# Layer 1's eight experts on 15 tiles of 128 tokens sorted by expert, in place of all experts on all tokens

**Profiler page.** The page is one execution under the profiler, slowest core; times in us unless marked ns, Lnnn a source line. Parts: engine busy times, 40 slices in busy tenths (PEclk is TensorE's granted clock), DMA queues, the critical chain, the costliest instruction groups (busy, mean ns, idle before and its releaser), DMA issues. The chain is left out here.

```text
span 1150.6 us, 15643 instructions
## 1 busy us (share of the span) xinstructions
PE 949.3 (83%) x5673; PEld 649.8 (56%) x5673; DVE 581.6 (51%) x1264; ACT 439.1 (38%) x769; POOL 223.4 (19%) x258
## 2 busy tenths in 40 slices
PE   6885799759947459999777968998699988879998
PEld 4673345349935236777537832233366676747776
DVE  4885446265377553111765857775264448631111
ACT  2341445433323013334352414776332233333443
POOL 0552301000053030000373534001000013320110
PEclk9995979869969759999997976999899989978999
DMA  7004410215410000110000051400001010000111
GB/s 305 1 33 106 127 31 23 111 73 160 138 33 0 1 0 19 38 37 19 1 1 1 2 133 36 116 22 2 0 29 41 27 38 1 1 1 19 37 37 37
DMA packets 30159, 52.72 MB, mean 46 GB/s; under 512 B 3152, under 2 KB 22800, under 8 KB 29712
## 3 DMA queue, kind: packets, MB, share of 16 engines
q1 hardware_dynamic: 29584, 50.83, 14.7%
q0 software_dynamic: 512, 1.05, 0.4%
HBM read 43.81 MB, written 7.86 MB: 45 GB/s over the span
## 5 line engine op out<-in xcount | busy, mean ns | idle before, releaser
L2334 PE MATMUL psum<-xT_all,wexp 128*128 128x512 f32 x400 | 184.9, 607 | 1.2 <-issue 0.7
L1502 DVE TENSOR_REDUCE arena<-psum 128x2 f32<-128x1024 f32 (+3 forms) x128 | 127.1, 1020 | 78.8 <-PE psum L2111 49.1
L1031 ACT ACTIVATE arena<-psum 128x512 f32<-128x512 f32 (+3 forms) x256 | 115.9, 516 | 85.1 <-PE psum L2124 47.4
L2334 PEld LDWEIGHTS psum<-xT_all,wexp 128*128 128x128 f32 x400 | 74.6, 196 | 78.9 <-issue 73.9
L732 POOL TENSOR_TENSOR rstd<-var,held 128x8 f32<-128x8 f32 (+3 forms) x22 | 46.1, 2116 | 375.1 <-DVE var L1257 362.2
L2349 PEld LDWEIGHTS psum<-wexp,arena 128*128 128x128 f32 x800 | 95.9, 195 | 15.0 <-issue 14.8
L2108 PE MATMUL psum<-arena 72*128 72x512 bf16 (+3 forms) x256 | 82.7, 395 | 25.1 <-DMA arena<-parts_q 12.3
L2036 PE MATMUL psum<-values_out_all,arena 128*128 128x128 f32 x560 | 77.0, 285 | 26.7 <-ACT arena L995 26.7
L2349 PE MATMUL psum<-wexp,arena 128*128 128x128 f32 x800 | 96.2, 278 | 0.0
L807 POOL TENSOR_TENSOR arena<-arena,small 128x616 f32<-128x616 f32 x56 | 67.9, 1215 | 124.9 <-DVE small L1434 124.6
L1781 DVE SCALAR_TENSOR_TENSOR x_res<-psum,arena,x_res 128x128 f32<-128x128 f32 x136 | 38.4, 344 | 101.9 <-PE psum L2349 101.7
(11 more groups left out here) (289 smaller groups left out, 1488.1 us busy)
## 6 DMA issues: line engine op xcount, KB each, us to landing
wexp<-experts SPq DMA_DIRECT2D x24, 514.0 KB, 3.7
parts_k<-wexp SPq DMA_DIRECT2D x12, 384.0 KB, 2.9
arena<-parts_k SPq DMA_DIRECT2D x48, 96.0 KB
arena<-parts_q SPq DMA_DIRECT2D x48, 96.0 KB
arena<-experts SPq DMA_DIRECT2D x8, 514.0 KB, 3.6
arena<-rows SPq DMA_DIRECT2D x8, 512.0 KB, 8.1
wexp<-experts SPq DMA_DIRECT2D x9, 384.0 KB, 3.2
held<-packed SPq DMA_DIRECT2D x1, 2375.0 KB, 15.6
```

The costliest lines, as they stand in the source:

```text
L1031: act.activation(p_self[:, n % 2, kt % 2, j, lo:S], bank(t_bank("keys", c, k), lo, S), ACT.Exp, scale=DS ** -0.5).then_inc(ut_ok, 1)
L1502: dve.tensor_reduce(top[:, x % 2, qt, j:j + 2], src, AX_X, ALU.max, negate=True).then_inc(us_ok, 1)
L2334: mm(bank(c, 0, BANK), wexp[:, side, c * P:(c + 1) * P], xT_all[:, b * S:(b + 1) * S], start=True, stop=True).then_inc(h_ps, 1)
```

**Starting point.**

- median of three runs: 1155.62 us (1153.92 to 1157.77)
- profiled execution, first to last instruction (the only time recorded for it): 1150.6 us
- mean granted TensorE clock: 0.900 of full speed
- TensorE matmul busy: 949.3 us, 83%
- VectorE busy: 581.6 us, 51%
- ScalarE busy: 439.1 us, 38%
- GpSimd busy: 223.4 us, 19%
- TensorE busy, 455 to 545 us (inside layer 1's experts): 90.00 of 90.00 us, clock 1.00
- VectorE busy in the same stretch: 15.91 us
- ScalarE busy in the same stretch: 36.69 us
- TensorE busy, 260 to 300 us (inside layer 0's experts): 40.00 of 40.00 us, clock 1.00

**Reference program.**

```python
def _moe(x, Wg, W1, b1, W2, b2):
    S, B, _ = x.shape
    xf = x.reshape(S * B, D)
    logits = xf @ Wg.T
    idx = jnp.argmax(logits, axis=-1)
    out = jnp.zeros_like(xf)
    for e in range(E):
        m = (idx == e)[:, None].astype(xf.dtype)
        h = jax.nn.relu(xf @ W1[e] + b1[e])
        out = out + m * (h @ W2[e] + b2[e])
    return out.reshape(S, B, D)
```

**Patch.** The 1024 tokens are sorted by expert into tiles of 128, each expert beginning a new tile, which takes at most 1024 / 128 + 8 - 1 = 15 tiles. VectorE and TensorE count the places (`places1`); a token's row number goes to `slot_i`, a tile's expert to `tile_e`. SyncE reads each tile's expert number from SBUF and loads its weights into one of four buffers. Each of the 15 tiles is picked with eight products by a matrix of ones and noughts, goes through the two layers, and is stored to HBM; GpSimd gathers the answers by token with eight indirect DMAs, and VectorE adds them to `r_res`. The products by the biases and the turning of the gates stand ahead of the first pick, and the centring of layer 2's weights stands behind the second tile. Unused tiles are computed too, with expert 7. The semaphore counts of the later layers are shifted.

```diff
+TILES1 = B * S // P + 8 - 1
...
+def queue_constants():
+
+    e = np.arange(8)
+    wide = lambda v: np.broadcast_to(np.asarray(v, np.float32).reshape(1, -1), (P, np.size(v)))
+    return {
+        "r_steps": wide(P * e),
+        "r_ahead": wide(P * (e[None, :] < e[:, None])),
+        "r_within": wide(e[None, :] <= e[:, None]),
+        "r_tile": wide(np.arange(16)),
     }
 
...
+        tile_e = sb("tile_e", [P, 16], I32)
...
+        AFTER0, HELD0, STORED0, BACK0 = E0, 2 + E0, 16 * (1 + E0 // 4), 16 * 4
         GROUPS, TICKS, LEAD = 4 * B, 8 * 4 * B, 12
         ROWS = 72
-        KB = [2 * n for n in np.cumsum([0, 0, 8, 9, 8]).tolist()]
-        HB = [0, 0, 64, 64, 128]
+        KB = [2 * n for n in np.cumsum([0, 0, 0, 9, 8]).tolist()]
+        HB = [0, 0, 0, 0, 64]
         HPB = [4 * n for n in KB]
-        WB = [[0, 0], [0, 0], [4, 4], [9, 8]]
+        WB = [[0, 0], [0, 0], [0, 0], [5, 4]]
...
-            for l in range(1, 4):
+            def queues1():
+
+                def weights(j):
+                    e = sp.value_load(tile_e[0:1, j:j + 1], min_val=0, max_val=7)
+                    src = experts[1].rearrange("e p n -> p e n")[:, bass.ds(e, 1), :]
+                    sp.dma_start(W0[j % 4].unsqueeze(1), src).then_inc(w0_in[j % 4], 16)
+
+                sp.wait_ge(tiles_ok, 1)
+                for j in range(4):
+                    weights(j)
+                for j in range(TILES1):
+                    if j + 4 < TILES1:
+                        sp.wait_ge(d_O, AFTER0 + j + 1)
+                        weights(j + 4)
+                    sp.wait_ge(d_y, HELD0 + j + 1)
+                    sp.dma_start(answers[j * P:(j + 1) * P, :], D["y"][:, j % 4 * P:(j % 4 + 1) * P]).then_inc(d_stored[j % 4], 16)
+
+            queues1()
+            for l in range(2, 4):
...
+            def queues1():
+
+                pool.wait_ge(slots_ok, 2)
+                for side in range(4):
+                    pool.wait_ge(d_stored[side], STORED0 + 16 * len(range(side, TILES1, 4)))
+                for t in range(NT):
+                    pool.indirect_dma_start(D["back"][:, t * P:(t + 1) * P], None, answers,
+                                            bass.IndirectOffsetOnAxis(ap=slot_i[:, t:t + 1], axis=0)).then_inc(d_back[t // TB], 16)
...
+            def experts1():
+
+                turned_gates(1)
+                for j in range(TILES1):
+                    act.wait_ge(w0_in[j % 4], 16 * (E0 // 4 + j // 4 + 1))
+                    if j >= 2:
+                        act.wait_ge(d_O, AFTER0 + j - 1)
+                    act.wait_ge(d_H, AFTER0 + j + 1)
+                    for c in range(4):
+                        last = act.activation(D["h"][:, j % 2 * BANK + c * P:j % 2 * BANK + (c + 1) * P],
+                                              bank(2 + j % 2, c * P, (c + 1) * P), ACT.Relu,
+                                              bias=W0[j % 4][:, 1024 + c:1025 + c])
+                    last.then_inc(d_h, 1)
...
-                if l in (1, 3):
-                    dve.wait_ge(lg_ok, l // 2 + 1)
-                if l == 1:
-                    top_mask(ga, LG, 0, shape)
-                    dve.tensor_copy(G_, ga).then_inc(gate_ok, 1)
-                elif l == 3:
+                if l == 3:
+                    dve.wait_ge(lg_ok, 2)
...
+            def places1():
+                n, E_ = NT * 8, 8
+                shape = [P, NT, E_]
+                t3 = lambda v: v[:, 0:n].rearrange("p (t e) -> p t e", e=E_)
+                e8 = lambda v: v.rearrange("p (e k) -> p e k", k=8)
+                square = [P, 8, 8]
+                m, pre, ga = t3(M["m12"]), t3(M["pre"]), t3(M["ga"])
+                tiles_of, start = small[:, 0, 32:40], small[:, 0, 40:48]
+                ended = small[:, 1, 32:40]
+                dve.wait_ge(lg_ok, 1)
+                top_mask(m, t3(logits), 0, shape)
+                step.then(dve.memset(pre[:, 0, :], 0.0))
+                for t in range(1, NT):
+                    step.then(dve.tensor_tensor(pre[:, t, :], pre[:, t - 1, :], m[:, t - 1, :], ALU.add))
+                dve.tensor_tensor(M["tot"][:, 0:E_], pre[:, NT - 1, :], m[:, NT - 1, :], ALU.add).then_inc(g_m, 1)
+                dve.tensor_copy(gates[:, :, 0:E_], m).then_inc(gate_ok, 1)
+                dve.wait_ge(g_loc, 2)
+                step.then(dve.tensor_tensor(e8(M["mk"][:, 0:64]), bank(0, n, n + 8).unsqueeze(2).broadcast_to(square),
+                                            w("r_steps").unsqueeze(1).broadcast_to(square), ALU.is_gt))
+                step.then(dve.tensor_reduce(tiles_of, e8(M["mk"][:, 0:64]), AX_X, ALU.add))
+                each = tiles_of.unsqueeze(1).broadcast_to(square)
+                step.then(dve.tensor_tensor(e8(M["mk"][:, 64:128]), e8(w("r_ahead")), each, ALU.mult))
+                step.then(dve.tensor_reduce(start, e8(M["mk"][:, 64:128]), AX_X, ALU.add))
+                step.then(dve.tensor_tensor(ga, t3(bank(0, 0, n)), start.unsqueeze(1).broadcast_to(shape), ALU.add))
+                step.then(dve.tensor_tensor(ga, ga, m, ALU.mult))
+                step.then(dve.tensor_reduce(small[:, 0, 48:56], ga, AX_X, ALU.add))
+                dve.tensor_scalar(slot_i[:, 0:NT], small[:, 0, 48:56], 1.0, None, ALU.subtract).then_inc(slots_ok, 1)
+                step.then(dve.tensor_tensor(e8(M["mk"][:, 128:192]), e8(w("r_within")), each, ALU.mult))
+                step.then(dve.tensor_reduce(ended, e8(M["mk"][:, 128:192]), AX_X, ALU.add))
+                past = M["pre"][:, P:2 * P].rearrange("p (j e) -> p j e", e=8)
+                step.then(dve.tensor_tensor(past, ended.unsqueeze(1).broadcast_to([P, 16, 8]),
+                                            w("r_tile").unsqueeze(2).broadcast_to([P, 16, 8]), ALU.is_le))
+                step.then(dve.tensor_reduce(small[:, 1, 40:56], past, AX_X, ALU.add))
+                dve.tensor_scalar(tile_e[:, 0:16], small[:, 1, 40:56], 7.0, None, ALU.min).then_inc(tiles_ok, 1)
+
+            def experts1():
+
+                def features(j):
+                    dve.wait_ge(d_T, AFTER0 + j + 1)
+                    if j >= 2:
+                        dve.wait_ge(d_H, AFTER0 + j - 1)
+                    dve.tensor_copy(D["xe"][:, j % 2 * P:(j % 2 + 1) * P], bank(j % 2, 0, P)).then_inc(d_xe, 1)
+
+                def answer(j):
+                    dve.wait_ge(d_O, AFTER0 + j + 1)
+                    if j >= 4:
+                        dve.wait_ge(d_stored[j % 4], STORED0 + 16 * (j // 4))
+                    dve.tensor_copy(D["y"][:, j % 4 * P:(j % 4 + 1) * P], bank(4 + j % 2, 0, P)).then_inc(d_y, 1)
+
+                def selected(j):
+                    if j >= 2:
+                        dve.wait_ge(d_T, AFTER0 + j - 1)
+                    dve.scalar_tensor_tensor(chosen[j % 2].rearrange("p (t c) -> p t c", c=P),
+                                             w("places").unsqueeze(1).broadcast_to([P, NT, P]), float(P * j),
+                                             small[:, 0, 48:56].unsqueeze(2).broadcast_to([P, NT, P]),
+                                             ALU.add, ALU.is_equal).then_inc(d_hot, 1)
+
+                places1()
+                selected(0)
+                selected(1)
+                features(0)
+                selected(2)
+                features(1)
+                for j in range(TILES1):
+                    if j + 3 < TILES1:
+                        selected(j + 3)
+                    if j == 1:
+                        centre_weights()
+                    if j + 2 < TILES1:
+                        features(j + 2)
+                    answer(j)
+                add_biases(1)
+                for b in range(B):
+                    r_ = r_res[:, b * S:(b + 1) * S]
+                    dve.wait_ge(d_back[b], BACK0 + 16 * TB)
+                    step.then(dve.tensor_tensor(r_, r_, D["back"][:, b * S:(b + 1) * S], ALU.add))
...
-                        if l == 1:
-                            centre_weights()
...
+                elif l == 2:
+                    pe.wait_ge(d_y, HELD0 + TILES1)
+                    pe.wait_ge(b2_ok, 2)
...
+            def places1():
+                n = NT * 8
+                pe.wait_ge(g_m, 2)
+                mm(bank(0, n, n + 8), w("ones"), M["tot"][:, 0:8], start=True, stop=True)
+                mm(bank(0, 0, n), w("before"), M["m12"][:, 0:n], start=True, stop=True)
+                mm(bank(0, 0, n), w("ones"), M["pre"][:, 0:n], start=False, stop=True, skip_group_check=True).then_inc(g_loc, 1)
+
+            def experts1():
+
+                def queue(j):
+                    pe.wait_ge(d_hot, AFTER0 + j + 1)
+                    if j >= 2:
+                        pe.wait_ge(d_xe, HELD0 + j - 1)
+                    for t in range(NT):
+                        last = mm(bank(j % 2, 0, P), r_res[:, t * P:(t + 1) * P], chosen[j % 2][:, t * P:(t + 1) * P],
+                                  start=(t == 0), stop=(t == NT - 1))
```

(48 more changed lines are left out.)

**Predicted.** TensorE was taken to pace layer 1's expert stage; 10 us ahead, 2 us centring stall, 59 us tiles and 15 us tail make 86 us in place of 122, 36 us less: 1119 us predicted, between 1110 and 1129.

**After the run.** The kernel now needs 3.5% less time.

The changed kernel takes 1116.19 us (median of 4 runs, 1112.90 to 1117.62) against 1156.69 us of the kernel before: 0.9653 of its time, 95% interval 0.9627 to 0.9679. Run again beside the later experiments, it took 0.9642 (0.9610 to 0.9673). The forecast was 1119 us.

A forecast was written before the change was run, and what follows sets the result against it.

The forecast's parts named there:

- TensorE sets the pace of a sorted tile: Layer 1's expert stage: 15 sorted tiles at layer 0's mean of 3.95 us each, start and tail included, 59 us.
- The sorting ahead costs 10 us: Ahead of the picks: some 28 small VectorE operations, a TensorE round, turned gates and biases, together about 10 us.
- The loads hide behind the picks: Expert weights, requested once a tile's expert is known: the first tile's DMA takes 3.7 us, partly hidden behind two picks.
- The forecast's way to a slower kernel: Address reading, load and buffer wait run serially: 7 us a tile, 105 us for 15, kernel about 1166 us; slower 0.03.
- The centring stalls TensorE by 2 us: Centring layer 2's weights on VectorE after the first tiles may stall TensorE some 2 us.
- The tail costs 15 us: Behind the last tile: wait for the first gather, eight gathers, wait for use, and addition, 15 us, all exposed.
- The overlap of layer 2's preparation may give back a microsecond: Layer 2's preparation on TensorE can overlap the exposed tail, which may give back a microsecond.

**Why the prediction was right.**

The forecast was 1119 us (1110 to 1129) for a kernel that took 1156.69 us, and 1116.19 us were measured. The main cause is the one forecast: the expert stage of layer 1, in which TensorE had multiplied all 1024 tokens by all eight experts, fell from 122.0 us to 87.5 us, and everything outside it only from 1028.6 to 1028.3 us. Before, TensorE computed 8 tiles with 8 experts each, 64 pairs at 1.9 us with all that belongs to the stage; now it computes 15 sorted tiles, 3.57 us each with the pick where nothing disturbs them, and pays 26 us for the sorting ahead and the bringing back behind.

**TensorE sets the pace of a sorted tile.** Right. With three of the 15 tiles left out, the tiles took 10.71 us less, 3.57 us each. The forecast took 3.95 us, layer 0's mean with its start and tail, which suits a sum of 15 tiles with start and tail: 59 us and 2 us for the centring were forecast, 61.6 us measured from the first pick's product to the last copy. That it fits so closely is in part luck. Layer 0's 63.1 us begin at VectorE's first choice of tokens, at 247.41 us, and TensorE's first pick starts there at 248.69; counted as the 61.6 us are, its rows give 58 for 15 tiles. The 1.6 us by which 61.6 exceed 58 and 2 are about what the centring's stall took beyond its 2 us (3.8 us in all).

**The sorting ahead costs 10 us.** It took 11.4 us up to TensorE's first pick, 8.0 of them up to VectorE's first choice of tokens. Moving the turned gates and the bias products behind the last tile took 2.1 us off it, so about a fifth was no sorting at all; the forecast had counted that work in, without a price of its own.

**The loads hide behind the picks.** Right. With the experts' numbers fixed and the first loads asked for 8.8 us earlier, the stage was 87.6 us as against 87.5. The forecast's way to a slower kernel, loads that run one behind another at 7 us a tile, was of the right size, though no row stood behind its 7 us: with the weights asked for two tiles ahead instead of four, still into four buffers, a tile took 6.3 to 8.2 us and the kernel 1159.87 us, all the gain gone. What kept it away is the distance of four tiles; three were not tried.

**The centring stalls TensorE by 2 us.** Right, 2.1 us, but the step left out what follows. In five of eight profiles with this stall the granted clock then fell from 1.00 to 0.50, that is from 2.4 to 1.2 GHz, and the next tile took 1.6 us more. With the centring moved to where VectorE waited for TensorE anyway, the tiles were evenly 3.57 us apart and the stage 82.8 us. That the stall brings the fall on is likely, since none of four profiles without the stall has it, but not shown.

**The tail costs 15 us.** Right, 14.6 us. Two plain DMAs in place of the eight gathers made it 7.6 us, so half of it goes with GpSimd issuing eight gathers 1.25 us apart.

**The overlap of layer 2's preparation may give back a microsecond.** Right in size in the profiles: the rest of the kernel was 0.8 us shorter, and with the preparation held until the answers were back 2.3 us longer than that. The parts are larger than the forecast's one number. VectorE's norms wait for the preparation's first products, and with the overlap the products of layer 2's attention started 2.5 us sooner behind the stage than in the kernel before; but TensorE had idled meanwhile, and twelve records at a granted clock of 0.50 took 7.13 us in place of 5.40, 1.7 us given back.

In sum 86 us were forecast for the stage and 87.5 and 84.4 us measured in two executions of one program, so that the hit within 1.5 us is also one on a number that moves by 3. The error in the time, 2.8 us, is smaller than the spread of the runs. The drop of the medians, 40.5 us, is larger than the 36 forecast, and larger than the 34.8 between the two profiles. The profiled execution of the kernel before was a quick one (span 1150.6 us, its runs 1152.21 to 1165.09 us), and that of the changed kernel the slowest of four; where the slower runs of the kernel before lose their time was not seen, since no other profile of it was taken.

The experiments lead to a better kernel. With the centring moved to where VectorE waits for TensorE, the gates and biases behind the last tile, 44 products of constants that nobody reads on TensorE, and the moments taken by halves, it took 1104.62 us, 0.9554 (0.9517 to 0.9592) of the kernel before, where the changed kernel beside it took 0.9642 (0.9610 to 0.9673). With the two moves alone it was 1110.70 us, and with 15 products of constants more 1107.88; that 44 products and halved moments beat that is not shown.

**What to carry to other kernels.**

Price a scheme that another stage of the same kernel already runs from that stage's rows, with its start and tail; and ask for data whose address is computed late as many tiles ahead as its landing time needs, since here four tiles hid it and two gave up the whole gain. Work that is put into an engine's slack costs nothing only if the slack at that point is longer than the work: 5.5 us of centring on VectorE in a tile of 3.57 us stopped TensorE, and the same work placed where VectorE waited was free. A short idle stretch of TensorE can cost more than its length (here 1.93 us cost 2.1 or 3.8 us), and how much changes from run to run, so compare stages by their landmarks in the trace and not by one time.

**What the hardware showed that was not expected.**

The same program met the same 1.93 us without work on TensorE twice; once the granted clock fell from 1.00 to 0.50 (2.4 to 1.2 GHz) when work had run again for about 1.3 us (an estimate from the 0.82 granted in the 2 us from 458 to 460 us), once it stayed. In the same way the way from the logits to the first hidden product took 17.95 us and 16.37 us: from 442 to 446 us the granted clock was 0.54 in the one and 1.00 in the other, over the same products. The Trainium skill, "TensorE: Matmul & The Clock Gate", in its part 1 on the clock gate, says that the window in which activity is watched runs freely and does not start with the kernel; two outcomes of one program agree with that.

Products whose result nobody reads moved the rise of the clock ahead of the first pick: of the four stretches from 428 to 446 us, all had been granted 0.50 or 0.54; with 15 such products the clock was 0.70 in the first and 1.00 from 434 us on, though TensorE was at work for only 1.42 of the 4 us from 434 to 438 us. Twenty such products placed at the head of an idle stretch of 10 us, and done after 4.7 us, gained nothing: TensorE idled 5.5 us behind them, the eight records that turn the tokens took 1.97 us as without them, and the granted clock from 420 to 424 us was 0.50.
